# Graph attention, two layers: h + 1 in the attention rows, elu without a pass that writes y, and a new order of the work

## What was changed

The evacuations of h1 and h2 add 1, so that every row holds h + 1, its column of sums f + 1, and the weighted mean of the rows is y + 1. The elu is then max(y + 1, exp(min(y, 0))) and the missing -1 is added where the residual is added. VectorE no longer writes y: ScalarE's first activation takes 1 - (sum)/Z from the sums with a negative 1/Z as its scale, and VectorE's maximum multiplies the sums by 1/Z itself. For the first attention the negative Z comes with the gather, from a second constant column (-1). For the second it is made by a negation on VectorE. f1 and f2 lose their 1 again in small passes per batch. Every engine's list has a new order; some staging places of the weights and of adj move to other buffers.

```diff
         def h1_evac(b, t):
-            act.activation(rows[:, t, 0:C], bank[0][:, 0:C], ACT.Copy).then_inc(S["h1_0"], 1)
+            act.activation(rows[:, t, 0:C], bank[0][:, 0:C], ACT.Copy, bias=1.0).then_inc(S["h1_0"], 1)
...
         def columns(b):
-            dve.tensor_copy(fc[:, :, :], rows[:, :, O:C].rearrange("p t c -> p c t")).then_inc(S["fc_copied"], 1)
+            dve.tensor_scalar(fc[:, :, :], rows[:, :, O:C].rearrange("p t c -> p c t"), -1.0, None, ALU.add)\
+                .then_inc(S["fc_copied"], 1)
...
         def all_max(b):                      # GpSimd
             pool.memset(rows[:, :, O], 1.0).then_inc(S["ones"], 1)
+            pool.memset(rows[:, :, O + 1], -1.0).then_inc(S["ones"], 1)
...
         def gather(b, t):                    # GpSimd
-            w.wait_ge(S["y1"], NT * b + t - 3)
+            w.wait_ge(S["q1"], n - SG + 1)
...
         def gather_sum(b, t):                # VectorE
...
-            dve.reciprocal(rz1[:, t:t + 1], got[:, t % 4, O:O + 1]).then_inc(S["rz1_done"], 1)
-            w.wait_ge(S["rz1_done"], NT * b + t + 1)
-            if t >= 2:
-                w.wait_ge(S["pe_q"], NT * b + t - 1)
-            dve.tensor_scalar(halves(q1b[:, t % 2, :]), halves(got[:, t % 4, 0:R])[:, :, 0:O], rz1[:, t:t + 1], None,
-                              ALU.mult).then_inc(S["y1"], 1)
+            dve.reciprocal(rz1[:, t, :], g[:, O:C]).then_inc(S["rz1_done"], 1)
...
         def exp1(b, t):                      # ScalarE
-            w.wait_ge(S["y1"], NT * b + t + 1)
-            act.activation(e, q1b[:, t % 2, :], ACT.Relu, scale=-1.0).then_inc(S["r1"], 1)
+            w.wait_ge(S["rz1_done"], n + 1)
+            act.activation(halves(e), halves(got[:, n % SG, 0:R])[:, :, 0:O], ACT.Relu, bias=one1[:, 0:1],
+                           scale=rz1[:, t, 1:2]).then_inc(S["r1"], 1)
             act.activation(e, e, ACT.Exp, scale=-1.0).then_inc(S["e1a"], 1)
             act.activation(e, e, ACT.Exp, bias=minus1[:, 0:1]).then_inc(S["e1"], 1)
...
         def elu1(b, t):                      # VectorE
             w.wait_ge(S["e1"], n + 1)
-            dve.scalar_tensor_tensor(q1b[:, t % 2, :], e1b[:, t % 2, :], -1.0, q1b[:, t % 2, :],
-                                     ALU.add, ALU.max).then_inc(S["q1"], 1)
+            if t >= 2:
+                w.wait_ge(S["pe_q"], n - 1)
+            dve.scalar_tensor_tensor(halves(q1b[:, t % 2, :]), halves(got[:, n % SG, 0:R])[:, :, 0:O], rz1[:, t, 0:1],
+                                     halves(e1b[:, t % 2, :]), ALU.mult, ALU.max).then_inc(S["q1"], 1)
...
         def heads(b, t):                     # VectorE, second attention
             w.wait_ge(S["p_exp"], NT * b + t + 1)
-            dve.reciprocal(rz2[:, t:t + 1], zs[:, t:t + 1]).then_inc(S["rz2_done"], 1)
-            w.wait_ge(S["rz2_done"], NT * b + t + 1)
-            w.wait_ge(S["pe_ag"], NT * b + t + 1)
-            dve.tensor_scalar(qb[:, t % 2, :], bank[7][:, 0:O], rz2[:, t:t + 1], None, ALU.mult).then_inc(S["y2"], 1)
+            dve.tensor_scalar(zs[:, t, 1:2], zs[:, t, 0:1], -1.0, None, ALU.mult).then_inc(S["z_neg"], 1)
+            w.wait_ge(S["z_neg"], NT * b + t + 1)
+            dve.reciprocal(rz2[:, t, :], zs[:, t, :]).then_inc(S["rz2_done"], 1)
...
         def exp2(b, t):                      # ScalarE
-            w.wait_ge(S["y2"], NT * b + t + 1)
-            act.activation(e, qb[:, t % 2, :], ACT.Relu, scale=-1.0).then_inc(S["r2"], 1)
+            w.wait_ge(S["rz2_done"], NT * b + t + 1)
+            w.wait_ge(S["pe_ag"], NT * b + t + 1)
+            act.activation(e, bank[7][:, 0:O], ACT.Relu, bias=one1[:, 0:1], scale=rz2[:, t, 1:2]).then_inc(S["r2"], 1)
...
         def elu2(b, t):                      # VectorE
             w.wait_ge(S["e2"], NT * b + t + 1)
-            dve.scalar_tensor_tensor(q, eb[:, t % 2, :], -1.0, q, ALU.add, ALU.max).then_inc(S["q2"], 1)
+            dve.scalar_tensor_tensor(q, bank[7][:, 0:O], rz2[:, t, 0:1], eb[:, t % 2, :], ALU.mult, ALU.max)\
+                .then_inc(S["q2"], 1)
             w.wait_ge(S["q2"], NT * b + t + 1)
-            dve.tensor_tensor(q, q, bank[7][:, O:2 * O], ALU.add).then_inc(S["w2_done"], 1)
+            dve.scalar_tensor_tensor(q, q, -1.0, bank[7][:, O:2 * O], ALU.add, ALU.add).then_inc(S["w2_done"], 1)
...
         def body(i):                         # VectorE
+            logits(i + 1, 0)
+            logits(i + 1, 1)
+            heads(i + 1, 0)
             p_copy(i + 1, 0)
-            u_low(i + 2, 7)
-            logits(i + 1, 1)
+            o1_evac(i + 3, 2)
             logits(i + 1, 2)
-            o1_low(i + 3, 1)
-            heads(i + 1, 0)
-            norm_out(i, 3)
-            p_copy(i + 1, 1)
-            elu2(i + 1, 0)
-            logits(i + 1, 3)
             gather_sum(i + 2, 0)
...
         def body(i):                         # TensorE
...
-            sums_v(i + 3, 0)
             proj2(i + 2, 7)
-            sums_u(i + 3, 0)
-            rest_v(i + 3, 0)
-            sums_v(i + 3, 1)
-            rest_u(i + 3, 0)
+            rest_u(i + 3, 5)
+            rest_v(i + 3, 5)
```

More of the change, by code:

```diff
@@ L172, in gnn_layer_kernel, with gathers, gathered @@
         live = range(B)
+        def gathers(i, tiles):
+            return 16 * len(range(i, tiles, SG))
+        def gathered(w, b):
+            for i in range(SG):
+                w.wait_ge(S[f"ld_g{i}"], gathers(i, NT * b))
         @block.sync
@@ L194, in store_u @@
                     return
-                for i in range(4):
-                    w.wait_ge(S[f"ld_g{i}"], 32 * b)
+                gathered(w, b)
                 w.wait_ge(S["st_zero"], 32)
@@ L213, in load_res @@
                     return
+                if b == 0 and c == 0:
+                    w.wait_ge(S["noD_done"], NT)
                 w.wait_ge(S[f"st_o{c % 2}"], 16 * (2 * b + c // 2))
@@ L458, in agg @@
                 for c in range(NT):
-                    mm = nc.tensor.matmul(bank[7][:, 0:O], pt[:, t % 2, c * P:(c + 1) * P], h2[:, c, 0:O],
+                    s = (2 * (NT * b + t) + c // 4) % SH
+                    mm = nc.tensor.matmul(bank[7][:, 0:O], pt[:, s, (c % 4) * P:(c % 4 + 1) * P], h2[:, c, 0:O],
                                           start=c == 0, stop=c == NT - 1)
@@ L488, in body @@
+                agg(i + 1, 0)
                 proj1(i + 3, 3, 1)
                 mlp1(i + 3, 3, 0)
+                p_transpose(i + 1, 2, 0)
+                g_transpose(i + 2, 0)
+                mlp1(i + 3, 3, 1)
+                proj1(i + 3, 4, 0)
+                p_transpose(i + 1, 2, 1)
+                g_transpose(i + 2, 1)
+                agg(i + 1, 1)
+                proj1(i + 3, 4, 1)
+                proj1(i + 3, 5, 0)
+                g_transpose(i + 2, 2)
+                p_transpose(i + 1, 3, 0)
@@ L499, in body @@
[L499 to L504, removed]
+                g_transpose(i + 2, 4)
+                proj1(i + 3, 6, 1)
+                g_transpose(i + 2, 5)
+                p_transpose(i + 1, 4, 1)
+                proj1(i + 3, 7, 0)
+                agg(i + 1, 3)
+                g_transpose(i + 2, 6)
+                proj1(i + 3, 7, 1)
@@ L525, in body @@
                 below(i + 3, 4)
-                p_transpose(i + 1, 7, 0)
+                p_transpose(i + 1, 6, 0)
                 below(i + 3, 5)
                 below(i + 3, 6)
+                p_transpose(i + 1, 6, 1)
+                below(i + 3, 7)
+                mlp1(i + 4, 1, 0)
+                agg(i + 1, 5)
+                mlp2(i + 2, 3)
+                p_transpose(i + 1, 7, 0)
+                agg(i + 1, 6)
                 p_transpose(i + 1, 7, 1)
-                below(i + 3, 7)
@@ L531, in body @@
-                agg(i + 1, 6)
-                mlp1(i + 4, 1, 0)
-                proj2(i + 2, 0)
                 mlp1(i + 4, 1, 1)
                 agg(i + 1, 7)
-                mlp2(i + 2, 3)
                 proj1(i + 4, 0, 0)
+                proj2(i + 2, 0)
+                sums_u(i + 3, 0)
+                sums_v(i + 3, 0)
                 proj2(i + 2, 1)
+                rest_u(i + 3, 0)
+                rest_v(i + 3, 0)
+                sums_u(i + 3, 1)
+                sums_v(i + 3, 1)
@@ L539, in body @@
                 proj2(i + 2, 2)
+                rest_u(i + 3, 1)
+                rest_v(i + 3, 1)
+                sums_u(i + 3, 2)
+                sums_v(i + 3, 2)
                 proj2(i + 2, 3)
+                rest_u(i + 3, 2)
+                rest_v(i + 3, 2)
+                sums_u(i + 3, 3)
+                sums_v(i + 3, 3)
                 proj2(i + 2, 4)
+                rest_u(i + 3, 3)
                 proj2(i + 2, 5)
+                rest_v(i + 3, 3)
+                sums_u(i + 3, 4)
@@ L543, in body @@
+                sums_v(i + 3, 4)
                 proj2(i + 2, 6)
[L544 removed]
+                rest_u(i + 3, 4)
+                rest_v(i + 3, 4)
+                sums_u(i + 3, 5)
+                sums_v(i + 3, 5)
```

(217 more changed lines are left out.)

308 lines of the change are left out of this document (106 added, 202 removed).

## The computation

```python
# x: (16, 1024, 256) f32, adj: (1024, 1024) of 0 and 1; H = 512, O = 256
def _gat(inp, adj_mask, W, a):
    h = inp @ W
    f1, f2 = h @ a[:F_, 0], h @ a[F_:, 0]
    e = leaky_relu(f1[:, :, None] + f2[:, None, :], 0.2)
    if adj_mask is not None:
        e = where(adj_mask[None] > 0, e, -9e15)
    return elu(softmax(e, axis=2) @ h)          # per batch

o1  = relu(x @ mlp1_w + mlp1_b)
g   = elu(_gat(o1, None, W_fc, a_fc)) + o1       # first attention: all pairs
o2  = relu(g @ mlp2_w + mlp2_b)
r   = relu(elu(_gat(o2, adj, W_hand, a_hand)) + o2)   # second: masked by adj
out = layernorm(x + r)                           # eps 1e-5, no scale, no shift
```

## The kernel as it stood

| | before |
|---|---|
| median of 3 runs | 2010.28 us |
| profiled execution | 2015.0 us |
| its span | 2013.2 us |
| TensorE (PE) busy | 1874.7 us, 93% |
| weight loads (PEld) | 1721.3 us, 85% |
| VectorE (DVE) | 1638.7 us, 81% |
| ScalarE (ACT) | 1407.8 us, 70% |
| GpSimd (POOL) | 353.4 us, 18% |
| chain that ended last | PE 78%, DMA 7%, DVE 7%, issue 3%, ACT 2% |

### Profiler output for the unedited kernel

One profiled execution on the slowest core, in us unless ns is written; L12 is line 12 of the kernel. 1 busy time (PEld: TensorE's weight loads), 2 busy tenths in 40 slices (PEclk: granted clock), 3 DMA queues, 4 the chain that ended last, 5 costly groups with the idle time before them and its releaser, 6 DMA issues.

```text
span 2013.2 us, 38013 instructions
## 1 busy us (share of the span) xinstructions
PE 1874.7 (93%) x12736; PEld 1721.3 (85%) x12736; DVE 1638.7 (81%) x3546; ACT 1407.8 (70%) x2657; POOL 353.4 (18%) x426
## 2 busy tenths in 40 slices
PE   4788999999999999999999999999999999988865
PEld 3687999989899998989999998999989899987654
DVE  4365897979899897979889797888979798987945
ACT  1466777777777677777777777777777777766633
POOL 0111112122211112222211212121121222211000
PEclk8889999999999999999999999999999999999888
DMA  5162516254351615335161634525163442516101
GB/s 173 48 232 70 171 68 228 78 174 143 105 186 65 220 60 191 127 122 185 64 205 59 208 110 152 164 77 185 68 206 100 164 154 101 183 50 212 58 26 37
DMA packets 123333, 263.06 MB, mean 131 GB/s; under 512 B 13826, under 2 KB 30978, under 8 KB 123140
## 3 DMA queue, kind: packets, MB, share of 16 engines
q1 hardware_dynamic: 94468, 159.17, 23.5%
q0 software_dynamic: 28672, 101.47, 15.0%
HBM read 142.35 MB, written 118.23 MB: 129 GB/s over the span
## 4 chain that ended last, share of the span: by engine, by line
PE 78%; DMA 7%; DVE 7%; issue 3%; ACT 2%; SPq 1%; POOL 1%; POOLq 0%; DVEq 0%; ACTq 0%
PE pair L459 20%; PE pair L285 8%; PE pair L303 8%; PE pair L287 8%; PE pair L286 8%; PE pair L350 5%; PE pair L447 5%; PE pair L423 5%; PE pair L352 5%; PE pair L391 3%; DMA sums<-share 3%; PE pair L457 1%; DMA got<-sums,idx 1%; DMA out<-vb 1%; DVE above L631 1%
## 5 line engine op out<-in xcount | busy, mean ns | idle before, releaser
L459 PE MATMUL pair<-h,pt 128*128 128x256 f32 x2048 | 473.9, 385 | 0.0
L459 PEld LDWEIGHTS pair<-h,pt 128*128 128x128 f32 x2048 | 385.5, 193 | 51.0
L285 PE MATMUL pair<-wfh,o1h 128*128 128x258 f32 x1024 | 312.0, 305 | 20.3 <-DVE o1l L583 14.6
L287 PE MATMUL pair<-wfh,o1l 128*128 128x258 f32 x1024 | 290.8, 284 | 0.0
L286 PE MATMUL pair<-wfl,o1h 128*128 128x258 f32 x1024 | 290.8, 284 | 0.0
L303 PE MATMUL pair<-xf,w1f 128*128 128x256 f32 x1024 | 252.3, 392 | 20.9 <-DMA xf<-in_xT 13.0
L1256 POOL DMA_INDIRECT got<-sums,idx x128 | 140.0, 1094 | 561.1 <-DMA sums<-share 506.3
L303 PEld LDWEIGHTS pair<-xf,w1f 128*128 128x128 f32 x1024 | 192.7, 195 | 45.6 <-issue 21.7
L285 PEld LDWEIGHTS pair<-wfh,o1h 128*128 128x128 f32 x1024 | 195.3, 191 | 23.4 <-DVE o1l L583 16.3
L1091 ACT ACTIVATE xm<-xm,mn 128x1024 f32<-128x1024 f32 x128 | 146.7, 1146 | 91.7 <-DVE mn L734 91.1
L286 PEld LDWEIGHTS pair<-wfl,o1h 128*128 128x128 f32 x1024 | 196.6, 192 | 1.2
(11 more groups left out here) (129 smaller groups left out, 4486.5 us busy)
## 6 DMA issues: line engine op xcount, KB each, us to landing
sums<-share SPq DMA_DIRECT2D x256, 258.0 KB, 2.4
rows<-sorted_rows SPq DMA_DIRECT2D x128, 258.0 KB, 4.3
xf<-in_xT SPq DMA_DIRECT2D x64, 256.0 KB, 3.9
vb<-in_x SPq DMA_DIRECT2D x64, 256.0 KB, 2.8
out<-vb SPq DMA_DIRECT2D x64, 256.0 KB, 2.1
got<-in_adj SPq DMA_DIRECT2D x4, 512.0 KB, 10.3
sorted_rows<-rows,idx POOLq DMA_INDIRECT x128, 3.0
got<-sums,idx POOLq DMA_INDIRECT x128, 5.4
```

The lines of the kernel that those rows point to most:

```text
L285: nc.tensor.matmul(dst, ah_, bh_, start=start, stop=False)
L287: return nc.tensor.matmul(dst, al_, bh_, start=False, stop=stop)
L459: mm = nc.tensor.matmul(bank[7][:, 0:O], pt[:, t % 2, c * P:(c + 1) * P], h2[:, c, 0:O], start=c == 0, stop=c == NT - 1)
```

## Expected

The prediction took TensorE to bound the middle of the run. From 2010 us it took 5 us for the middle and 5 us for the end, giving 2000 us, 8 in 10 between 1987 and 2011 us.

## On the chip

The edit saved 1.2% of the run time.

The changed kernel takes 1987.03 us (median of 4 runs, 1986.32 to 1987.79) beside 2011.28 us of the kernel before: a ratio of 0.9878, 95% interval 0.9861 to 0.9895, so about 24.5 us less. The forecast was 2000 us, 10 us less. The profiled execution has a span of 1985.8 us (2013.2 us before).

The account below looks back on a forecast made before the run.

Parts of the forecast that it names:

- the sign: Whole kernel: faster by over 0.2% with chance 0.71, within 0.2% 0.15, slower by over 0.2% 0.14.
- The ceiling: Middle of the run, 200 to 1703 us: at most TensorE's 19 us of idle time can be won; 5 us taken.
- nearly all of the freed time hidden: Middle of the run: VectorE about 105 us less busy, nearly all of it beside a busy TensorE.
- The sum: VectorE: y passes of 62.3 and 61.9 us go, negations of 19 us come, maxima last about as long: 105 us less.
- The end: Last batch: 0.53 us saved on five of eight tiles, 2.6 us; 2.4 us more in the 107 us before.
- The start: Start of the run: no change counted.
- The rival's first step: Gathered buffers held until the maximum reads them; TensorE waits, 1 us lost per period: 2019 us; chance of slower 0.14.

## Looking back

### Why the prediction was right about the sign and wrong about the size

**The main cause.** The largest part of the gain is VectorE's freed time together with a new order that makes use of it, some 15 of the 24.5 us; the other 9.7 us come with the shorter way from sums to maximum. Kernels with equal VectorE time tell them apart; to some of them idle maxima were added, passes of VectorE whose result nothing reads. The new arithmetic in the old order, with idle maxima that bring VectorE back to the 1638 us of the kernel before, takes 0.9952 of that kernel's time: about 9.7 us come from taking the y passes out of their places, between the sums and the activations. The new order on top of that, at the same load, has 0.9930: about 4.4 us more, an amount that the intervals hardly separate from nothing. Without the idle maxima it is the changed kernel, 0.9878: about 10.5 us are VectorE's time, some 71 us of which were freed. The intervals, about 3.5 us to either side, don't rank the first part against the last. And how the 15 us divide depends on which change comes first: in the old order VectorE's time is worth only about 5.8 us (0.9952 to 0.9923), and the new order then brings 9.1 us (0.9923 to 0.9878).

The traces show how the two hang together. From start to start, the matmuls of the prefix and suffix sums, with those of h2 that stand among them, take 23.1 us of a batch in the kernel before, 23.1 and 23.3 us with the new arithmetic in the old order (without and with the idle maxima), and 21.7 us in the new order, with or without them. All other matmuls take 92.8 us before, 92.0 and 92.3 us in the old order, and in the new order 92.9 us, but 93.9 us with the idle maxima. So the new order takes 1.4 us per batch out of the sums, waits like those shown below, and brings some in elsewhere, and it keeps the gain only while VectorE's time is free: of the 15.0 us that twelve batches won, 12.0 us went away again when that time was put back.

**The ceiling was the step that failed.** The prediction said that, since no matmul is taken away, the middle of the run can win at most the 19 us in which TensorE is idle, and took a quarter, 5 us. Twelve middle batches alone won 15.0 us, and TensorE's idle time in them stayed at 16 us: what fell was its busy time, from 1374.3 to 1359.8 us with the same 9554 matmul records. A busy record can hold a wait. In the kernel before, TensorE's row in the middle of the sums reads (start us, us):

```profile
902.47 0.29 PE L350 MATMUL pair<-xb,m_ge 128*128 128x258 f32 x1
902.59 0.28 PE L352 MATMUL pair<-xb,m_ge 128*128 128x258 f32 x1
902.75 0.39 PE L350 MATMUL pair<-xb,m_gt 128*128 128x258 f32 x1
902.97 0.28 PE L352 MATMUL pair<-xb,m_gt 128*128 128x258 f32 x1
903.09 0.29 PE L350 MATMUL pair<-xb,m_gt 128*128 128x258 f32 x1
```

Such matmuls start 0.12 us apart when nothing holds them up, and each record lasts 0.28 us, so it covers the starts of the next two. At 902.59 and 902.75 the next start comes 0.16 and 0.22 us later: 0.14 us lost, and no idle time on record, because the record before is still running or is drawn longer (0.39 us). In the changed kernel the same stretch reads:

```profile
784.01 0.28 PE L364 MATMUL pair<-xb,m_le 128*128 128x258 f32 x1
784.13 0.29 PE L362 MATMUL pair<-xb,m_le 128*128 128x258 f32 x1
784.25 0.28 PE L364 MATMUL pair<-xb,m_le 128*128 128x258 f32 x1
784.37 0.28 PE L362 MATMUL pair<-xb,m_ge 128*128 128x258 f32 x1
784.49 0.28 PE L364 MATMUL pair<-xb,m_ge 128*128 128x258 f32 x1
```

By the typical distances between starts a batch's matmuls take about 111.7 us, an estimate from the trace before; against it TensorE lost about 4.2 us per batch before and 2.9 us after, while the idle time shows 1.4 and 1.3 us. The Trainium skill, page "Trainium Kernel Development and Optimization", section Performance Expectations, calls matmul busy time a bad metric for how close a kernel is to its roofline, because matmuls are pipelined. The trace agrees: the same matmuls count 14.5 us less.

**VectorE's time was not worthless beside a busy TensorE.** The prediction called nearly all of the freed time hidden. Put back, with VectorE as busy as in the kernel before, it costs the changed kernel about 14 us (1987.0 to 2001.1 us; 10.5 us by the ratios to the kernel before). The amount matters more than evenly: 39 us put back cost nothing that can be measured (ratio 0.9871), 70 us cost about 10.5 us, 137 us about 62 us (ratio 1.0187). Busy for 79% of the span, VectorE had some 40 us of reserve in this kernel and not much more.

**The size of that time was off too.** The prediction had VectorE 105 us less busy; it is 71.0 us. The sum assumed that the maxima would last as long as those that they replace. They take 744 ns in place of 684 and 480 in place of 415, 16 us in all. Another 12.5 us are overlaps: the records sum to 83.5 us less, but the busy time counts overlapping records once.

**The end was right in kind, and its size too small.** The prediction gave 5 us to the end: 0.53 us for each of five tiles of the last batch, 2.6 us, and 2.4 us in the stretch before. A tile gains 0.37 us (6.96 to 6.59 us from one product with h2, the aggregate, to the next), because ScalarE's first activation takes 563 ns where it took 411. From the last scaling of g2 (a small VectorE pass, once per batch) to the end it is 75.5 us in place of 79.5, but these 4.0 us are not 2.6 us and a little more of the same: some 3.2 us of them are the granted clock. Two of the eight aggregates of the last batch were slower in the trace before, and one in the trace after, where the others took 3.47 us (chain that ended last: start us, us, what). Before:

```profile
1945.69 5.66 PE pair L459 x16
...
1997.49 5.16 PE pair L459 x16
```

After:

```profile
1924.93 4.17 PE pair L472 x16
```

The mean granted clock was 0.61, 0.68 and 0.83 in these three, so partly at the lower of TensorE's two levels (1.2 GHz), and 1.00 in the others. Between the last scaling of g2 and the first aggregate TensorE had been busy for only 3.9 of 11.9 us before and 5.7 of 14.4 us after. The stretch from the last scaling of g2 but one to the last is 9.5 us shorter, where 2.4 were forecast, some of it work that moved ahead. In the old order, where no work has moved, the new arithmetic shortens it by 8.1 us (102.5 to 94.4 us), and by 4.1 us with VectorE's time put back (98.4 us), so the freed time counts here too.

**The start** was forecast unchanged; the first scaling of g2 comes at 210.8 us, before at 207.8 us, and the second 1.0 us later than before.

**The rival's first step happened and cost nothing that shows.** The prediction's strongest way to a slower kernel had gathered buffers held longer until the maximum has read them, and TensorE waiting for the gathers or the rank counts. GpSimd does now wait for the maximum before it gathers:

```profile
L1284 POOL DMA_INDIRECT got<-sums,idx x128 | 148.1, 1157 | 513.1 <-DMA sums<-share 289.3 <-DVE share L712 199.5 <-issue 24.4
```

The kernel before had it wait 23.7 us for VectorE. But VectorE's own wait for gathered rows fell from 28.9 to 3.9 us in all, so the gathers are still early enough, and TensorE's wait for the rank counts fell from 19.8 to 12.2 us.

**What stays open.** The 9.7 us of the y passes' places hold things that no run separates: the half microsecond that each pass added between the aggregate and the activations, and the stop of VectorE's list at the second attention's y until the aggregate was done (93.0 us of waiting in the kernel before; in the changed kernel ScalarE does that waiting). Every kernel with the new arithmetic also hands back two buffers in smaller pieces (o1 and the transposed exponentials) and stages weights elsewhere, which no run took back alone. The idle maxima stand behind the reciprocals, so VectorE's time was put back at two places of its list, and another place may cost more or less. Why the new order needs the new arithmetic is shown in part: with y written as before and the new order, the kernel took 2221.7 us, and 2059.0 us with y of the first attention written in place in the gathered buffer, but the places of the second y pass in that order were not searched for.

### What to carry to other kernels

Don't take the idle time of a pipelined TensorE as the ceiling of what a change can win: compare the distance between starts of equal matmuls with the shortest that the trace shows, and count what is above it. Before calling an engine's time free because another is busy, put a known load on it: here 39 us were free and the next 31 us cost about 12 us. Size that load by the busy time on the page, not by the sum of its records. And a pass that stands between a producer and a consumer in an engine's fixed list costs by its place as well as by its length (here 9.7 us with VectorE's busy time kept): let the consumer read the sums itself. An order is worth what the load leaves of it: this one took waits out of TensorE's sums whatever VectorE did, and lost as much elsewhere while VectorE was loaded as before.

### What the hardware showed that I had not expected

- A ScalarE activation whose scale and bias are columns (one value per partition) took 806 ns over 128 x 512, where the same activation with constants took 626 ns: 180 ns more. (The new one also reads two halves of a wider row.) Over 128 x 256, where the new one reads PSUM, it was 152 ns more (411 to 563 ns). The Trainium skill, page "ScalarE: Activation LUTs", section "What `ACT_TABLE_LOAD` costs", gives about 93 ns for each such operand; the 180 ns agree, with two of them.
- Records of VectorE passes overlap: 256 idle maxima of 266, 403 and 666 ns (68.1, 103.2 and 170.6 us by their records) raised VectorE's busy time by 39, 72 and 135 us, about 0.11 to 0.14 us less per pass.
- A maximum that reads PSUM and scales by a column (128 x 256) took 480 ns, as long as the scale alone had taken (484 ns), so on VectorE the fused pass does the work of two passes of 484 and 415 ns.
